# All down products of the two GELU stages on fp32r halves

### What does this kernel compute?

```python
HID = [128, 256, 384, 512, 128, 256, 384, 512]     # hidden widths of 8 experts, L = 128
h = x @ down_w + down_b
for k in range(TOP_K):                              # 2 experts of each token
    mask = jax.nn.one_hot(topi[..., k], E)
    for e, (w1, b1, w2, b2) in enumerate(expert_params):
        hm = h * mask[..., e:e + 1]
        acc = acc + (_gelu(_gelu(hm) @ w1 + b1) @ w2 + b2)
    out = out + acc * gate[..., k:k + 1]
out = out + 0.1 * (_gelu(_gelu(h) @ shared_w1 + shared_b1) @ shared_w2 + shared_b2)
out = out @ up_w + up_b + (_gelu(x) @ core_w + core_b)
```

### What does the change do?

The list of the units whose down product is made from halves now holds all 21 units and no longer 14 of them. Every place that asks for `SPLIT` follows from it: the high half (ScalarE), the low half (VectorE), the down product (TensorE) and the counts that the semaphores are compared with.

```diff
-        SPLIT = [u for u in range(UNITS) if u % 3 != 1]
+        SPLIT = list(range(UNITS))
```

### What does the profiler show before the change?

The page is one execution under the profiler, slowest core; times in us unless marked ns, Lnnn a source line. Parts: engine busy times, 40 slices in busy tenths (PEclk is TensorE's granted clock), DMA queues, the critical chain, the costliest instruction groups (busy, mean ns, idle before and its releaser), DMA issues. The chain is left out here.

```text
span 2854.8 us, 42851 instructions
## 1 busy us (share of the span) xinstructions
PE 2562.2 (90%) x12732; PEld 1637.2 (57%) x12732; DVE 2045.1 (72%) x4099; ACT 1414.4 (50%) x2627; POOL 771.1 (27%) x732
## 2 busy tenths in 40 slices
PE   6999988699999999599999899996888878789999
PEld 5888865244444444388888677773332322257776
DVE  5666658677777776266665777866899998967786
ACT  3233223166666666323322666754455555366665
POOL 1011000123333333210100212204666767621220
PEclk9999999699999999799999799997888988889999
DMA  4212115523323322031121111101112221111221
GB/s 162 67 45 74 57 61 192 130 50 77 75 66 75 76 71 51 23 114 63 49 67 45 49 41 60 60 30 62 60 60 69 69 64 60 37 60 48 64 74 52
DMA packets 146939, 193.32 MB, mean 68 GB/s; under 512 B 22848, under 2 KB 85248, under 8 KB 146560
## 3 DMA queue, kind: packets, MB, share of 16 engines
q1 hardware_dynamic: 146816, 191.84, 22.6%
HBM read 164.88 MB, written 26.51 MB: 67 GB/s over the span
## 5 line engine op out<-in xcount | busy, mean ns | idle before, releaser
L1706 DVE TENSOR_REDUCE a_max_of<-a_a 128x1 f32<-128x512 f32 (+3 forms) x608 | 382.8, 659 | 137.0 <-PE a_a L1785 81.8
L1634 ACT ACTIVATE a_probs<-a_b 128x512 f32<-128x512 f32 (+3 forms) x768 | 334.8, 499 | 144.8 <-PE a_b L1797 112.8
L2150 POOL TENSOR_TENSOR a_hc<-a_h,a_c_ring 128x512 f32<-128x512 f32 x256 | 324.7, 1275 | 84.0 <-DVE a_h L2076 74.6
L773 DVE SCALAR_TENSOR_TENSOR a_hid<-a_u,a_gelu_b,a_gate_bc 128x512 f32<-128x512 f32 x320 | 236.7, 744 | 121.9 <-ACT a_u L969 97.3
L376 ACT ACTIVATE a_silu<-a_x 128x512 f32<-128x512 f32 x160 | 95.4, 597 | 454.8 <-PE a_x L466 454.8
L2311 PE MATMUL a_y<-a_hc,w_ident 128*128 128x512 f32 x512 | 313.8, 715 | 6.9 <-POOL a_hc L2150 6.1
L2215 ACT ACTIVATE a_decay<-a_delta,a_a_neg 128x512 f32<-128x512 f32 x256 | 182.9, 720 | 221.5 <-DVE a_h L2076 214.7
L233 DVE TENSOR_TENSOR a_prod<-a_silu,a_x 128x512 f32<-128x512 f32 x160 | 110.0, 687 | 233.3 <-PE a_x L472 226.4
L969 ACT ACTIVATE a_u<-a_u,w_f_b 128x512 f32<-128x512 f32 x336 | 220.1, 656 | 104.8 <-PE a_u L1074 103.3
L1781 PE MATMUL a_a<-a_k_stack,a_q_stack 96*128 96x512 bf16 (+3 forms) x768 | 235.0, 345 | 35.1 <-DMA a_k_stack<-qk_parts 20.3
L1797 PE MATMUL a_b<-a_q_stack,a_k_stack 99*128 99x512 bf16 (+3 forms) x768 | 197.7, 332 | 11.3 <-ACT a_probs L1634 7.3
(11 more groups left out here) (252 smaller groups left out, 6009.6 us busy)
## 6 DMA issues: line engine op xcount, KB each, us to landing
a_gate_bc<-gate_rows SPq DMA_DIRECT2D x288, 256.0 KB, 4.5
a_c_ring<-c_rows SPq DMA_DIRECT2D x128, 256.0 KB, 3.1
qk_parts<-a1i_parts SPq DMA_DIRECT2D x96, 128.0 KB
v_rows<-a1i_v_pad SPq DMA_DIRECT2D x8, 1024.0 KB, 5.7
a_v_group<-v_rows SPq DMA_DIRECT2D x16, 512.0 KB, 4.6
a_inv_wide<-den_rows SPq DMA_DIRECT2D x64, 128.0 KB, 2.6
a_q_stack<-qk_parts SPq DMA_DIRECT2D x32, 192.0 KB, 3.0
a_k_stack<-qk_parts SPq DMA_DIRECT2D x96, 64.0 KB, 3.0
```

Source lines behind the costliest of these rows:

```text
L773: dve.scalar_tensor_tensor(out=out, in0=act_out, scalar=gelu_b1[:, u:u + 1], in1=gate_bc[:, e, :], op0=ALU.subtract, op1=ALU.mult).then_in ...
L1634: act.activation(probs[:, j % 2, h, lo:hi], b_ps[:, n % 3, lo % HALF:(hi - 1) % HALF + 1], ACT.Exp, scale=float(T) ** -0.5).then_inc(s_exp, 1)
L1706: dve.tensor_reduce(max_of[:, lo // HALF, heads[0]:heads[-1] + 1, i], a_ps[:, n % 2, 0:len(heads) * (hi - lo)].rearrange("p (h k) -> p h k ...
L2150: pool.tensor_tensor(hc[:, s % 4, :], h[:, s % 4, :], c_ring[:, i % RING, :], ALU.mult).then_inc(s_hc, 1)
```

### What were the times without the change?

| | |
|---|---|
| Time, median of 3 runs | 2858.35 us (2853.58 to 2860.28) |
| Profiled execution: its time, its span | 2856.54 us, 2854.8 us |
| Busy TensorE, VectorE, ScalarE, GpSimd in the span | 2562.2, 2045.1, 1414.4, 771.1 us |
| Granted TensorE clock, mean | 0.939 of full |
| From 1700 to 1800 us, in the first GELU stage: TensorE, VectorE, ScalarE | 98.72, 81.02, 68.89 us busy |
| Low half of a unit, VectorE, L781 | 224 times, mean 796 ns |
| High half of a unit, ScalarE, L965 | 224 times, mean 627 ns |
| Hidden tile, VectorE, L773 | 320 times, mean 744 ns |

### Did it help?

Change in run time: +2.2%.

The changed kernel took 2918.03 us (2915.97 to 2926.14), beside 2859.12 us for the kernel before: 1.0215 times as long, 95% interval 1.0192 to 1.0239. It is slower by 59 us, and the prediction of 2864 us (2841 to 2886) missed.

The account below looks back on a forecast made before the run. With VectorE and TensorE both full in mid-chunk, 3.6 us of added VectorE work less slack was to delay TensorE 1 to 1.5 us, less 1.1 saved: net 0.4 us, about 6 us over 16 chunks; 2864 us, range 2841 to 2886.

Parts of the forecast that it names:

- The direction: Middle of a GELU chunk: VectorE's added low halves, less slack, delay TensorE 1 to 1.5 us, against 1.1 us saved.
- The size of the products: Converted products on TensorE: plain fp32 takes 0.86 us, three fp32r matmuls 0.70 us, so 0.16 us less each.
- The saving that was to come back: TensorE in the GELU stages: seven shorter products a chunk give 1.1 us back, set against the delay from VectorE.
- The price of a low half: Each new low half occupies VectorE for 0.60 us, 4.2 us a chunk for seven, more where GpSimd works beside it.
- The slack: VectorE may lag 1 to 2.5 us before TensorE stalls, through three up-product PSUM buffers and a four-unit down-product lag.

### Why was the prediction wrong?

The main cause: the low halves that the change adds on VectorE (seven subtractions of 128x512 in a chunk of 512 tokens), made longer by waits behind GpSimd, set the pace of the middle of every chunk. With seven such subtractions a chunk added to the old kernel, and nothing else changed, it took 2915.64 us beside 2856.22 us, as much as the loss of 59 us, and a chunk grew by 4.52 us where the change made it grow by 4.99 (41.48 to 46.47); with the changed kernel's new low halves left out it took 2864.51 us. GpSimd's part: with its three wide operations of a chunk cut to one column, the changed kernel took 2871.08 us and not 2918.03.

1. *The direction.* That VectorE's added work would outweigh TensorE's saving was right. VectorE was already full in the middle of the chunk, and the changed kernel lost by what VectorE got.

2. *The size of the products.* One plain fp32 product was put at 0.86 us and the three fp32r matmuls at 0.70 us. The three still start within 0.70 us after the change, so this step held.

3. *The saving that was to come back.* The sum returned 1.1 us a chunk to TensorE. That failed: with the new low halves left out and the shorter products kept, a chunk took 41.87 us where it should have taken less than 41.48. In these stages TensorE's shorter work turned into waiting. TensorE was idle there for 1.29 us of a chunk where it had been for 0.42, 0.93 us of it in two waits for hidden tiles of VectorE. Why VectorE was late is not settled; the trace shows the table load for the router's exponential, whose result VectorE waits for, 0.54 us later behind a new high half.

4. *The price of a low half.* This term was mis-sized. It was put at 0.60 us, "more where GpSimd works beside it", and that "more" was left at zero in the sum. VectorE's time for low halves in a chunk, from start to start and without idle time, rose from 10.71 to 16.52 us: 5.81 us for seven, 0.83 us apiece rather than 0.60. In both kernels one low half starts inside each of GpSimd's three wide operations and waits for its end. In the changed kernel they start 0.80, 0.99 and 1.17 us into the operation, in the old one 1.58, 0.99 and 1.95 us: 3.70 us of waiting a chunk (the three hold VectorE for 5.50 us, and three undisturbed ones for 1.80), where it was 2.16 (0.93, 1.64 and 1.39 us, less 1.80).

5. *The slack.* This is the other mis-sized term. The time by which VectorE may fall behind before TensorE stalls was put at 1 to 2.5 us, to be taken off about 3.6 us of added work in the full stretch. That leaves 1.1 to 2.6 us and not the 1 to 1.5 us that the sum went on with; even so, less the saving of 1.1 us, the net would be 0 to 1.5 us a chunk, up to 24 us over 16 chunks. For the forecast net of 0.4 us a chunk, slack and saving together had to take up 3.2 of the 3.6 us. Measured, they took up 0.82 of 5.81 us, and 4.99 came out in the period. So of the 4.6 us a chunk that the sum missed, 2.2 lie in the added work (the price, and a seventh low half that was not counted in the full stretch) and 2.4 in slack and saving.

   The slack itself was there. With GpSimd's wide operations cut to one column, the old and the changed kernel stand at 41.46 and 42.79 us a chunk: 1.33 us for 4.1 us of added low halves (7 x 0.59), so slack and saving together took up 2.8 us. But the old kernel was already hiding its GpSimd waits, 2.16 us a chunk, in that slack: cutting GpSimd there changed nothing (2857.83 us beside 2856.22), while it took 47 us off the changed kernel (2918.03 to 2871.08, in two sessions).

The waiting also travels. VectorE's backlog holds up ScalarE's next high half, which stands ahead of the copy of a transposed tile, and TensorE waits for that copy: 2.4 us in three chunks of the changed kernel, a wait that the old kernel doesn't show.

The port behind this is described in the Trainium skill, "SBUF — State Buffer", section "Who interferes with whom": a VectorE instruction with two SBUF inputs contends with a GpSimd instruction that reads SBUF, and the one that comes second is blocked for the whole of the other. The trace agrees: six of six low halves (two SBUF inputs) that started inside a GpSimd operation ended 0.55 or 0.56 us after it, GpSimd's own operations took 0.13, 0.27 and 0.46 us longer where a low half was under way at their start, and a hidden tile with one SBUF input and one in PSUM kept its 0.74 us inside such an operation.

### What carries over to other kernels?

Before moving work to an engine that is full in a stretch, price each added instruction there beside whatever runs on GpSimd at that time, and count the waits that the kernel already hides in its slack: added work takes the slack first, and the old waits come out with the new. An engine at 81% over a stage can be at 100% for most of a chunk, so the average says nothing about room. And a saving on TensorE counts only in the stretches where TensorE's next wait doesn't end on another engine.

### What was not expected of the hardware?

A low half that starts inside a GpSimd operation doesn't slow down in proportion: it ends about 0.55 us after that operation does, up to 2235 ns in all where an undisturbed one is 681 ns. Both engines pay, though VectorE pays more. GpSimd's three operations took 2.03, 2.16 and 2.84 us where a low half was still under way at their start, and 1.90, 1.89 and 2.38 us where none was. The added 0.13, 0.27 and 0.46 us grow with what the low half still had to run, 0.28, 0.41 and 0.59 us.
